# A graph network on one core: x's first tile alone, constants blanked behind the first norms, permutation blocks over five tiles

## The edit

x's first tile is loaded by a transfer of its own ahead of W1's first piece, and tiles 1 to 4 behind that piece. VectorE first makes only the two identities and the epsilon, then the norms of tile 0, then those of tiles 1 to 4, and only then blanks and makes the other constants. The load of x's later tiles and the zeroing of the slots wait for this new point. The first 52 permutation blocks are spread over tiles 20 to 24 instead of 19 to 24.

```diff
-    HIST_TILES, PERM_TILES = (10, 19), (19, TILES)
+    HIST_TILES, PERM_TILES = (10, 19), (20, TILES)
...
-            load_x(0, 5, x_first)
+            load_x(0, 1, x_zero)
...
             load_piece(W1, 0, w1_in[0])
+            load_x(1, 5, x_first)
             sp.wait_ge(pads_done, 1)
...
-            sp.wait_ge(const_done, 1)
+            sp.wait_ge(blank_done, 1)
             sp.dma_start(slots_rows, slot_i[:, 0:WIDE[0]]).then_inc(slots_zeroed, 16)
...
-            square_roots(0, 0, 5)
+            square_roots(0, 0, 1)
...
             feed_tile(0)
+            square_roots(1, 1, 5)
             feed_tile(1)
...
-            link(dve.memset(zeros16[:, :], 0.0))
+            link(dve.memset(eps_col[:, :], EPS_LN))
+            dve.wait_ge(pool_const, 2)
+            link(dve.tensor_scalar(ident[:, :], iota16[:, 0:P], lane_no[:, 0:1], None, ALU.is_equal))
+            link(dve.tensor_scalar(ident16[:, :], iota16[:, 0:P], lane_no[:, 0:1], None, ALU.is_equal))
+            dve.nop().then_inc(const_done, 1)
+
+
+            dve.wait_ge(x_zero, 16)
+            norm_stats(0, 0, 1)
+            norm_apply(0, 0, 1)
+            dve.wait_ge(x_first, 16)
+            norm_stats(1, 1, 5)
+            norm_apply(1, 1, 5)
+            link(dve.memset(slot_i[:, :], 0))
             link(dve.memset(xb[:, LAST * D:], 0.0))
-            link(dve.memset(eps_col[:, :], EPS_LN))
-            link(dve.memset(slot_i[:, :], 0))
-            link(dve.memset(ones[:, :], 1.0))
+            dve.nop().then_inc(blank_done, 1)
             link(dve.memset(tile_f[:, :], -1.0))
             link(dve.memset(n_in[:, :], 0.0))
+            link(dve.memset(ones[:, :], 1.0))
+            link(dve.tensor_scalar(before[:, :], iota16[:, 0:P], lane_no[:, 0:1], None, ALU.is_gt))
+            link(dve.tensor_scalar(last_row[:, :], iota16[:, 0:TILES], float(LAST), 65536.0, ALU.is_equal, ALU.mult))
+            link(dve.tensor_scalar(last_col[:, :], lane_no[:, :], float(LAST), 65536.0, ALU.is_equal, ALU.mult))
             for o in orders:
                 link(dve.memset(o.hi[:, :], 0.0))
                 link(dve.memset(o.lo[:, :], 0.0))
+            link(dve.memset(zeros16[:, :], 0.0))
             dve.wait_ge(pool_const, 3)
-            link(dve.tensor_scalar(ident[:, :], iota16[:, 0:P], lane_no[:, 0:1], None, ALU.is_equal))
...
-            dve.wait_ge(x_first, 16)
-            norm_stats(0, 0, 5)
-            norm_apply(0, 0, 5)
             dve.wait_ge(e_in, 144)
             find_tiles(dst_i[:, :])
```

More of the change, by code:

```diff
@@ L277, in build_gnn @@
         values, expos, outs = rows[:, 0:2, :], rows[:, 2:4, :], rows[:, 4:7, :]
+        x_zero, blank_done = sem("x_zero"), sem("blank_done")
         x_first, x_mid, x_in, e_in, b_in = sem("x_first"), sem("x_mid"), sem("x_in"), sem("e_in"), sem("b_in")
@@ L428, in _ @@
                       allow_small_or_imprecise_dtypes=True).then_inc(pool_const, 1)
+            pool.iota(lane_no[:, :], [[1, 1]], base=0, channel_multiplier=1,
+                      allow_small_or_imprecise_dtypes=True).then_inc(pool_const, 1)
             pool.iota(iota4[:, :, :], [[1, P], [0, 4]], base=0, channel_multiplier=0,
-                      allow_small_or_imprecise_dtypes=True).then_inc(pool_const, 1)
-            pool.iota(lane_no[:, :], [[1, 1]], base=0, channel_multiplier=1,
                       allow_small_or_imprecise_dtypes=True).then_inc(pool_const, 1)
@@ L767, in _ @@
                 if t == 2:
-                    square_roots(1, 5, 15)
+                    square_roots(2, 5, 15)
                 if t == 10:
-                    square_roots(2, 15, TILES)
+                    square_roots(3, 15, TILES)
                 if t + 2 < TILES:
@@ L814, in _ @@
                 if k is not None:
-                    act.wait_ge(stats_done, 3 + k + 1)
+                    act.wait_ge(stats_done, 4 + k + 1)
                     act.activation(rstd[:, k:k + 1], mv[:, k, 1:2], ACT.Sqrt, bias=eps_col[:, 0:1]).then_inc(sqrt_done, 1)
@@ L1159, in _ @@
             dve.wait_ge(x_mid, 16)
-            norm_stats(1, 5, 15)
-            norm_apply(1, 5, 15)
+            norm_stats(2, 5, 15)
+            norm_apply(2, 5, 15)
             rank_dst()
@@ L1165, in _ @@
             dve.wait_ge(x_in, 32)
-            norm_stats(2, 15, TILES)
+            norm_stats(3, 15, TILES)
             order_dst()
-            norm_apply(2, 15, TILES)
+            norm_apply(3, 15, TILES)
             for c4 in range(BLOCKS):
@@ L1317, in _ @@
                 if k is not None:
-                    dve.wait_ge(sqrt_done, 3 + k + 1)
+                    dve.wait_ge(sqrt_done, 4 + k + 1)
                     dve.reciprocal(rstd[:, k:k + 1], rstd[:, k:k + 1]).then_inc(rstd_done, 1)
```

## What the kernel has to compute

```python
h = jnp.maximum(_layernorm(x, axis=-1), 0.0)
x = x + L0(h)                      # two _rgcn_conv with a relu between
def _rgcn_conv(x, W, Wroot, b, src, dst, etype):
    seg = dst * R + etype          # R = 8 relations
    sums = segment_sum(x[src], seg); cnt = segment_sum(ones, seg)
    mean = sums / jnp.maximum(cnt, 1.0)
    return x @ Wroot + b + jnp.einsum('nrd,rde->ne', mean, W)
h = jnp.maximum(_layernorm(x, axis=-1), 0.0)
x = x + L1(h)                      # attention over the same edges, softmax by src, elu
```

## Where the time went without the edit

| | before |
|---|---|
| time, median of 3 runs | 1926.54 us (1924.59 to 1927.41) |
| profiled execution: own time | 1927.28 us |
| profiled execution: span | 1925.5 us |
| busy: PE, DVE, ACT, POOL | 86%, 77%, 44%, 70% |
| 12 to 40 us: PE busy, DVE busy, granted clock | 25.74 us, 26.41 us, 1.00 |
| 40 to 96 us | 56.00 us, 53.60 us, 1.00 |
| 96 to 176 us | 78.05 us, 78.67 us, 1.00 |
| 206 to 219 us | 5.56 us, 12.16 us, 0.80 |
| 219 to 230 us | 11.00 us, 9.91 us, 0.77 |
| 230 to 260 us | 29.44 us, 22.48 us, 1.00 |
| 300 to 343 us | 40.59 us, 30.37 us, 1.00 |

### Profiler output for the unedited kernel

How to read it: one execution, slowest core, us unless ns; L and a number is a source line. 1 busy time by engine, 2 the same in 40 slices (tenths; PEclk the granted TensorE clock), 3 DMA queues, 4 the chain that set the end, 5 groups by cost and what they waited for, 6 DMA issues and landing times.

```text
span 1925.5 us, 31788 instructions
## 1 busy us (share of the span) xinstructions
PE 1662.5 (86%) x7477; PEld 1068.3 (55%) x7477; DVE 1486.8 (77%) x4838; ACT 843.7 (44%) x2293; POOL 1342.6 (70%) x1381
## 2 busy tenths in 40 slices
PE   7999899689899999997878887888688888888886
PEld 3556455456556655554445554554466656666564
DVE  8999877477577777538888888887577777777776
ACT  3422476255555555535555565654122222322222
POOL 0177775577777777747777777777577777777774
PEclk9999899699999999998999999999677887877887
DMA  6322111456656655543333333333111111111111
GB/s 218 135 84 89 55 56 58 128 140 167 161 148 164 157 159 155 156 139 99 107 106 106 106 107 104 107 107 106 49 34 34 34 34 34 36 34 33 34 34 27
DMA packets 102651, 184.98 MB, mean 96 GB/s; under 512 B 33442, under 2 KB 45196, under 8 KB 102476
## 3 DMA queue, kind: packets, MB, share of 16 engines
q0 software_dynamic: 56480, 117.16, 25.0%
q1 hardware_dynamic: 45996, 65.80, 9.7%
HBM read 126.06 MB, written 56.79 MB: 95 GB/s over the span
## 4 chain that ended last, share of the span: by engine, by line
POOL 37%; PE 25%; issue 14%; DVE 9%; DMA 8%; ACT 1%; DVEq 0%; POOLq 0%; ACTq 0%; SPq 0%
POOL arena L461 20%; POOL arena L449 17%; PE bank L605 10%; DMA arena<-y_rows,dst_idx 7%; PE bank L494 6%; DVE arena L1176 4%; PE turn L511 2%; PE turn L513 2%; DVE arena L1173 2%; PE turn L494 1%; PE turn L593 1%; DVE acc L1209 1%; PE turn L488 1%; DMA arena<-attention_rows,src_idx 1%; PE bank L647 1%
## 5 line engine op out<-in xcount | busy, mean ns | idle before, releaser
L449 POOL DMA_INDIRECT arena<-y_rows,dst_idx x782 | 754.3, 965 | 282.9 <-issue 208.1
L605 PE MATMUL bank<-arena,hot 128*128 x1664 | 481.9, 412 | 131.7 <-DMA arena<-y_rows,dst_idx 85.6
L461 POOL DMA_INDIRECT arena<-attention_rows,src_idx x416 | 403.8, 971 | 139.3 <-issue 125.2
L605 PEld LDWEIGHTS bank<-arena,hot 128*128 128x128 f32 x1664 | 294.4, 196 | 315.3 <-issue 287.4
L1209 DVE TENSOR_TENSOR acc<-bank,acc 128x256 f32 (+1 forms) x832 | 350.5, 421 | 100.5 <-PE bank L605 67.0
L709 PE MATMUL bank<-arena,hot 128*128 128x260 f32 x832 | 327.1, 524 | 72.6 <-DVE acc L1209 72.0
L494 PE MATMUL bank<-arena,hT 128*128 128x512 f32 x700 | 331.0, 602 | 1.8 <-ACT arena L764 1.7
L437 POOL DMA_INDIRECT slots<-arena x176 | 182.5, 1037 | 140.5 <-DVE arena L1070 84.4
L709 PEld LDWEIGHTS bank<-arena,hot 128*128 128x128 f32 x832 | 181.9, 248 | 177.5 <-ACT hot L841 81.8
L1209 DVE TENSOR_TENSOR xb<-bank,xb 128x256 f32 x416 | 172.4, 414 | 59.7 <-PE bank L605 55.1
L511 PE MATMUL turn<-arena 128*128 128x416 f16 (+1 forms) x608 | 208.9, 344 | 5.4 <-ACT arena L734 5.4
(11 more groups left out here) (236 smaller groups left out, 1983.3 us busy)
## 6 DMA issues: line engine op xcount, KB each, us to landing
y_rows<-arena SPq DMA_DIRECT2D x200, 256.0 KB, 2.6
arena<-y_rows,dst_idx POOLq DMA_INDIRECT x782, 2.8
arena<-attention_rows,src_idx POOLq DMA_INDIRECT x416, 2.5
arena<-in_L_gnn_W SPq DMA_DIRECT2D x16, 256.0 KB, 4.6
out<-arena SPq DMA_DIRECT2D x24, 128.0 KB, 2.0
slots<-arena POOLq DMA_INDIRECT x176
xb<-in_x SPq DMA_DIRECT2D x1, 1280.0 KB, 9.6
xb<-in_x SPq DMA_DIRECT2D x1, 1152.0 KB
```

Of the source, the lines that this page charges most:

```text
L449: pool.indirect_dma_start(out=ring_rows[layer][:, c % RING, :], out_offset=None, in_=y_dram[layer], in_offset=bass.IndirectOffsetOnAxis(ap ...
L461: pool.indirect_dma_start(out=arows[:, s, :], out_offset=None, in_=tab_dram, in_offset=bass.IndirectOffsetOnAxis(ap=by_src.idx[:, c:c + 1] ...
L605: last = pe.matmul(sum_ps[p % 3][:, v * D:(v + 1) * D], hot[:, ring_slot(g, 2 * h + v), :], ring_rows[layer][:, bass.ds(places[2 * h + v], ...
```

## On the chip

New time over old: 0.9972, so close to no change.

| | before | after |
|---|---|---|
| time, median (7 runs each) | 1925.38 us (1924.29 to 1927.41) | 1919.71 us (1916.08 to 1921.49) |
| profiled execution: own time | 1927.28 us | 1916.08 us |
| profiled execution: span | 1925.5 us | 1914.3 us |
| first histogram block on VectorE, behind the norms that need the last square roots | 100.91 us | 105.94 us |
| first permutation matmul | 218.44 us | 223.75 us |

The ratio is 0.9972, with a 95% interval of 0.9961 to 0.9982: by the ratio 0.28% or 5.4 us faster (the two medians lie 5.67 us apart). The change acts before the first gather, and there the two traces differ by 6.08 us (346.57 - 340.49). The profiled execution after is the fastest of its seven; the other 5.1 us between the two spans lie behind the first gather, in stages whose code is the same.

What follows compares the result with a forecast made beforehand. TensorE was taken to bound the kernel around 206 to 345 us. About 9.5 us gained there and 4.8 us given back at the start made 1926.5 - 9.5 + 4.8 = 1921.8 us, range 1917.5 to 1926.2.

Steps and rivals of the forecast that it cites:

- The wait at tile 19 is filled: TensorE at tile 19: about 8.1 us of moved-in work fills its waits of 6.17 us for VectorE and 1.28 for ScalarE.
- The half clock behind it goes too: TensorE behind the tile 19 wait: the half-speed stretch at the first permutation blocks disappears, gaining about 2.8 us.
- Denser blocks let ScalarE cost 1 us more: TensorE's permutation stage: denser blocks may make ScalarE cost TensorE 1 us more, within the gain of about 9.5 us.
- The blanking makes VectorE's search late: VectorE at the start: some 5 us of memsets behind the first norms move the search from 12.08 to about 15.6 us.
- TensorE begins 5 us earlier and then waits some 9 us for the counts: TensorE in tile 1: it begins some 5 us earlier but can't use this, idling some 9 us for VectorE's counts.
- The 4.8 us are 3 us of counts and up to 3.5 us of half clock on TensorE: Start: TensorE leaves the counts 3 us later, half clock costs up to 3.5 more; 4.8 us taken, inherited by the histogram.
- A slower kernel through late scatters that hold up the slot list: End of permutation: x's tiles 1 to 4 land late, scatters delay slot list; 13 us given back, 1930.5 us; slower 0.07.

## Afterwards

### Why the prediction was right, and where it missed

The main cause of the measured outcome: the permutation blocks, moved to the last five tiles, fill TensorE's wait for VectorE's tile table and keep its clock up. With this alone the kernel was 11.0 us faster (ratio 0.9943, 0.9922 to 0.9964). The new start gives about half of it back: alone it made the kernel 5.4 us slower (ratio 1.0028, 1.0017 to 1.0039). The whole change measured 5.4 us faster, at 1919.71 us, and forecast were 1921.8 us.

- **The wait at tile 19 is filled.** Right. TensorE waited 6.17 and 1.28 us there, 7.45 in all; with the blocks at tile 20 it waits 0.24 us. The prediction priced this step by the length of the work that moves in, 8.1 us; no more than the idle time could be gained, and 7.21 us of it went away.
- **The half clock behind it goes too.** Right, and a little undersized: 2.8 us were forecast. The first sixteen matmuls of the permutation took 2.70 us instead of 5.18 (2.5 us), opening the sums 0.35 us less, and the piece behind them 0.2 us less. TensorE's rows show 7.45 us of idleness ahead of the slow stretch; the granted clock was 0.80 from 206 to 219 us and 0.77 from 219 to 230 us, and it is 1.00 in both once the gap is closed. The Trainium skill, "TensorE: Matmul & The Clock Gate", section "What's actually happening", says that the clock is set by how busy the engine has been recently; the trace agrees, with half clock behind this gap and none without it.
- **Denser blocks let ScalarE cost 1 us more.** It didn't. TensorE's waits for ScalarE in the permutation, the first one left out, were 4.1 us before (5.4 - 1.28) and 3.6 us after (3.8 - 0.24). With this the gain from tile 19 to the first gather is 11.15 us and not 9.5 (the pieces named here add up to 10.8 of it).
- **The blanking makes VectorE's search late.** Right. Forecast was a start at about 15.6 us instead of 12.08; it was 16.79 us, 4.71 us later. With the memsets put back in front of the first norms the first gather came 3.94 us earlier, so the blanking is most of it. The rest, 1.14 us at the search, is put down to the split norms.
- **TensorE begins 5 us earlier and then waits some 9 us for the counts.** Half right. It does wait for the counts, but 5.63 us. Its first product began only 1.13 us earlier, because ScalarE copies the turned first tile only behind the square roots of tiles 1 to 4 (5.30 us of waiting). The early first tile thus brought next to nothing even where it was meant to. No run moved this copy ahead of the square roots.
- **The 4.8 us are 3 us of counts and up to 3.5 us of half clock on TensorE, and reach the histogram because VectorE waits for ScalarE's last square roots.** The total and the route held, the terms did not. The first histogram block came 5.03 us later. VectorE does wait for the last square roots, 1.30 us in the kernel before and 1.46 with the change, and ScalarE takes them directly behind its copy of tile 9's root product, which TensorE began 4.87 us later (100.62 instead of 95.75 us). But the counts were 4.65 us later on TensorE (30.54 instead of 25.89 us) and not 3, because VectorE's search was later than forecast. The half clock behind them cost 1.65 us and not up to 3.5 (eight matmuls in 5.35 us instead of 3.70). And 1.4 us came back in tile 2, which took 6.87 us from its first piece to its root product instead of 8.26: the kernel before waited 1.12 us there for ScalarE's copies, which stand behind the square roots of tiles 5 to 14, and the changed kernel did not. The forecast left this tie out. Those square roots need VectorE's statistics, which were 4.72 us late, so a TensorE without any wait at the counts would have been about as late; only 0.15 of its 4.87 us are its own. With the sums of the counts moved one tile back this showed: TensorE waited 4.05 us at this tie, ran at half clock behind it, and VectorE waited 2.85 us at the last square roots. So the total came near 4.8 us partly by luck, as two wrong sizes and a missing tie balanced.
- **A slower kernel through late scatters that hold up the slot list.** The scatters did come late, but not late enough to cost time. GpSimd issued its last one at 332.42 us instead of 324.56, and the load of the slot list waited 6.4 us for them. It was issued at 335.37 us, 0.3 us behind its old place, and the loads that follow its landing went out at 337.80 us; VectorE used it at 338.80 us. About one microsecond of room is left, so a further gain with this start would soon meet it.

The gap of 11.2 us between the two profiled spans can't all be put down to the change. The stages behind the first gather took 1578.9 us before, 1573.8 us with the change, and between 1576.5 and 1581.9 us in the four experiments, though their code is the same. What makes them differ was not looked into.

### What to carry to other kernels

Before constants are moved off the front of an engine's program, look at whether that engine is waiting for a transfer there: five microseconds of memsets in the shadow of a load cost little, and behind it they delayed by 3.9 us a chain that the next 300 us hung on. If TensorE stands waiting while its own later work needs nothing from the engine it waits for, move the waiting work one step back; at tile 19 it gained the gap and the slow clock behind it. Look first for the next place where the two engines meet: moved a tile back, the sums of the counts only handed the wait to ScalarE's copies in tile 2. Idle time of the same length in several kernels need not be a fixed gap. If both engines start from one common event, the wait between them stays the same when both are late, so look at what stands ahead of the awaited instruction in the other engine's program.

### What was not expected of the hardware

The granted clock did not show TensorE's slow first products. In the kernel before it is 1.00 from 12 to 40 us, but ScalarE could copy the first piece only at 16.43 us, 3.3 us behind the first matmul at 13.14, and the next pieces 1.71 us apart. That comes near the pace of half clock (four matmuls in 3.25 us, and in 1.88 at full clock), but the clock shown is full. The transfers are dense there too (DMA share 1.10), and no run separates a slow clock from another cause. With the blocks alone, where the start of the program is the same, the first two copies stood at 16.80 and 19.30 us, and the counts came 1.16 us later than in the kernel before (27.05 against 25.89 us), again under a granted clock of 1.00. The end of the slow products thus differs by about a microsecond between two single executions with the same start; ScalarE's wait for VectorE's statistics in tile 2 took it up (the root product of that tile starts at 40.10 and 40.11 us).
